# Rows of each block written straight from per-dimension transposes, copies that read whole rows, one load for the first layer-0 tiles

### What does this kernel compute?

```python
e = jnp.stack([tbl_f[ids[:, f]] for f in range(39)], axis=1)        # (2048, 39, 16)
for idx, (W, b) in enumerate(params):                               # W: (39, fields of xk, 128)
    z = relu(jnp.einsum('bhd,bkd,hks->bsd', x0, xk, W) + b[None, :, None])
    if idx != n_layers - 1:
        xk = z[:, :64, :]; direct.append(z[:, 64:, :])
    else:
        direct.append(z)
logit = jnp.sum(jnp.concatenate(direct, axis=1), axis=-1)           # (2048, 256)
h = relu(concat([logit, dense_ctx]) @ W_top1 + b_top1)
h = relu(h @ W_top2 + b_top2)
y = h @ W_top3
```

### What was edited?

The fields of one column are now transposed by themselves: 4 transposes, one for each dimension, with the 39 fields of that dimension (every 16th element of `emb`) as the stationary operand, so that `side` holds 39 rows of 512, the layout of `rows_dram`. This is done once in each column, at step 0, two columns ahead, for columns 2 to 63; columns 0 and 1 are transposed at the start, column 1 into the bank `y[1]`. ScalarE copies 39 partitions, and two transfers write the 60 rows to `rows_dram`. `scratch` and the ordering transfer are gone; `copies` are read from `rows_dram` in runs of 20 whole rows. `x_rot` of column 0 comes in one load. The top network's parts move to other steps, and 22 instead of 24 lookups of block 1 are made ahead of the loop.

```diff
-TOP_AT = (5 * STEPS + 2, 5 * STEPS + 5, 6 * STEPS + 3, 6 * STEPS + 6, 6 * STEPS + 9)
+X_AT = 0
+TOP_AT = (5 * STEPS + 4, 5 * STEPS + 7, 6 * STEPS + 4, 6 * STEPS + 7, 7 * STEPS + 4)
-SIDES = sorted([(at, "x", n, i) for n in range(1, BT) for i, at in enumerate(x_steps(n))]
+SIDES = sorted([((g - 2) * STEPS + X_AT, "x", g, 0) for g in range(2, SLOTS)]
-EARLY = 24
+EARLY = 22
-        x_t = sb("x_t", [128, X_BLOCKS, 128])
+        x_t = sb("x_t", [128, C])
...
-            def x_to_scratch(n):
-                sp.wait_ge(side_read, side_count("x", n, 1))
-                to = scratch[n]
-                ...
-            def order_rows(n):
-                sp.wait_ge(x_out, (n + 1) * 16 * X_WRITES)
-                sp.dma_start(rows_dram[n].rearrange("q r c -> r q c"), by_block(n)).then_inc(rows_out, 16)
+            def write_rows(g):
+                sp.wait_ge(side_read, side_count("x", g, 0))
+                x = x_of(g)
+                to = rows_dram[g // 4, g % 4]
+                sp.dma_start(to[0:F0], x[0:F0]).then_inc(rows_out, 16)
+                sp.dma_start(to[F0:X_ROWS], x[0:X_ROWS - F0]).then_inc(rows_out, 16)
             def copy_rows(n, q):
+                sp.wait_ge(rows_out, (4 * n + q + 1) * 32)
                 for a in range(2):
-                    half = by_block(n)[a * T12:(a + 1) * T12, q].unsqueeze(0).to_broadcast([COPIES, T12, C])
-                    to = copies[n, q, a * COPIES:(a + 1) * COPIES].rearrange("k (t c) -> k t c", c=C)
-                    sp.dma_start(to, half).then_inc(copies_out[q], 16)
+                    half = rows_dram[n, q, a * T12:(a + 1) * T12].rearrange("r c -> (r c)")
+                    sp.dma_start(copies[n, q, a * COPIES:(a + 1) * COPIES],
+                                 half.unsqueeze(0).to_broadcast([COPIES, T12 * C])).then_inc(copies_out[q], 16)
...
-            x_to_scratch(0)
+            write_rows(0)
             load_ids(2)
-            sp.wait_ge(x_out, 16 * X_WRITES)
+            sp.wait_ge(rows_out, 32)
             load_rep(0)
-            for i in range(3):
-                load_first_rot(i)
+            load_rot(0)
             copy_rows(0, 0)
             for c in range(4):
                 load_x(0, c)
-            order_rows(0)
+            write_rows(1)
             copy_rows(0, 1)
...
-            def x_side(n, i, place):
-                if n > 0 and i == 0:
-                    act.wait_ge(x_out, n * 16 * X_WRITES)
+            def x_side(g, place):
+                if g > 1:
+                    act.wait_ge(rows_out, g * 32)
                 act.wait_ge(side_ready, place)
-                ...
+                bank = y[1] if g == 1 else side
+                nc.scalar.activation(x_of(g)[0:F0], bank[0:F0], ACT.Copy).then_inc(side_read, 1)
...
-                for b in range(X_BLOCKS - 1) if i == 0 else [X_BLOCKS - 1]:
-                    rows = min(128, F0 * D - b * 128)
-                    col = b * 128 if i == 0 else 0
-                    ins = nc.tensor.transpose(side[0:rows, col:col + 128], emb[:, n % 2, b * 128:b * 128 + rows], ident[:])
+                bank = y[1] if g == 1 else side
+                for e in range(DQ):
+                    fields = emb[:, n % 2].rearrange("p (f d) -> p d f", d=D)[:, q * DQ + e]
+                    ins = nc.tensor.transpose(bank[0:F0, e * 128:(e + 1) * 128], fields, ident[:])
                 ins.then_inc(side_ready, 1)
```

More of the change, by code:

```diff
@@ L43 @@
 X_ROWS = F0 + 3 * T0
-X_BLOCKS = -(-F0 * D // 128)
-X_REST = F0 * D - 128 * (X_BLOCKS - 1)
-X_WRITES = 4
 COPIES = 8
-TOP_AT = (5 * STEPS + 2, 5 * STEPS + 5, 6 * STEPS + 3, 6 * STEPS + 6, 6 * STEPS + 9)
+X_AT = 0
+TOP_AT = (5 * STEPS + 4, 5 * STEPS + 7, 6 * STEPS + 4, 6 * STEPS + 7, 7 * STEPS + 4)
 SIDE_LAG = 2
@@ L98, in instance @@
     return sum(has_chunk(s) for s in range(t + 1) if s % STEPS in LAST.values()) - 1
-def x_steps(n):
-    return 4 * STEPS * n - 2 * STEPS - 3, 4 * STEPS * n - 2 * STEPS
-SIDES = sorted([(at, "x", n, i) for n in range(1, BT) for i, at in enumerate(x_steps(n))]
+SIDES = sorted([((g - 2) * STEPS + X_AT, "x", g, 0) for g in range(2, SLOTS)]
                + [(4 * STEPS * n + at, "top", n, i) for n in range(BT) for i, at in enumerate(TOP_AT)])
@@ L113, in side_count @@
 def side_count(kind, n, i):
-    if kind == "x" and n == 0:
-        return i + 1
+    if kind == "x" and n < 2:
+        return n + 1
     return next(place for place, *rest in SIDE_OF.values() if rest == [kind, n, i])
 LOOKUPS_IN_STEP = (1, 2, 1, 0, 1, 1, 1, 1, 1, 1, 0)
-EARLY = 24
+EARLY = 22
 def lookup_steps(n):
     if n == 1:
-        return [max(f - EARLY, 0) for f in range(F0)]
-    begin, end = x_steps(n - 1)[0] - 4, x_steps(n)[0] - 4
+        late = [t for t in range(FIRST[1], 2 * STEPS - 3) for _ in range(2 if t >= STEPS and t % STEPS in (0, 1, 2, 4, 6) else 1)]
+        return [0] * EARLY + late[:F0 - EARLY]
+    begin, end = (4 * n - 6) * STEPS - 4, (4 * n - 2) * STEPS - 4
     return [t for t in range(begin, end) for _ in range(LOOKUPS_IN_STEP[t % STEPS])][:F0]
@@ L197, in build @@
         stage0 = [f[:, 0:T0 * S].rearrange("p (t s) -> p t s", s=S) for f in flat0]
-        scratch = nc.dram_tensor("scratch", (BT, X_ROWS * D, 128), FP32, kind="Internal").ap()
         rows_dram = nc.dram_tensor("rows_dram", (BT, DQ, X_ROWS, C), FP32, kind="Internal").ap()
@@ L212, in build @@
         low_weights = sem("low_weights")
-        x_out = sem("x_out")
         rows_out = sem("rows_out")
@@ L216, in build @@
         rep_in = sem("rep_in")
-        first_rot_in = [sem(f"first_rot_in{i}") for i in range(3)]
         rot_in = sem("rot_in")
@@ L239, in build, with x_of @@
         block = ctx.enter_context(nc.Block())
+        def x_of(g):
+            return direct["01"] if g == 1 else x_t
         def x_tiles(g, c):
@@ L271, in load_rep @@
                     sp.wait_ge(x0_ready, g)
[L272 to L277, removed]
-                sp.dma_start(x_rep[0:3 * F0], rows.unsqueeze(1).to_broadcast([F0, 3, C])).then_inc(rep_in, 16)
[L280 to L287, removed]
+                rows = rows_dram[g // 4, g % 4, 0:F0]
+                sp.dma_start(x_rep[0:3 * F0], rows.unsqueeze(1).to_broadcast([F0, 3, C])).then_inc(rep_in, 16)
             def load_rot(g):
-                sp.wait_ge(mult_s, chunks((g - 1) * STEPS + LAST[0]))
+                if g > 0:
+                    sp.wait_ge(mult_s, chunks((g - 1) * STEPS + LAST[0]))
                 rows = rows_dram[g // 4, g % 4]
@@ L348, in _ @@
                     load_rot(g + 1)
-                if g % 4 == 2 and g + 2 < SLOTS:
+                if g + 2 < SLOTS:
+                    write_rows(g + 2)
                     n = (g + 2) // 4
-                    x_to_scratch(n)
-                    if n + 2 < BT:
+                    if g % 4 == 2 and n + 2 < BT:
                         load_ids(n + 2)
@@ L362, in _ @@
                 if g + 2 < SLOTS:
[L363 to L366, removed]
+                    copy_rows((g + 2) // 4, (g + 2) % 4)
             sp.wait_ge(y_free, 16 * BT)
@@ L419, in _ @@
                         pool.wait_ge(ids_in[n % 2], (n // 2 + 1) * 16)
-                        pool.wait_ge(side_ready, side_count("x", n - 2, 1))
+                        pool.wait_ge(side_ready, side_count("x", 4 * n - 5, 0))
                 if has_chunk(t) and CHUNKS[t % STEPS][3]:
@@ L524, in _ @@
             act.wait_ge(pads, 1)
-            x_side(0, 0, 1)
-            x_side(0, 1, 2)
+            x_side(0, 1)
+            x_side(1, 2)
             copy_x0(0)
@@ L541, in _ @@
                     if kind == "x":
-                        x_side(n, i, place)
+                        x_side(n, place)
                     else:
@@ L559, in multiply @@
                 if layer == 0:
[L560 to L563, removed]
+                    if t % STEPS == 0:
+                        dve.wait_ge(rot_in, (g + 1) * 16)
                     dve.wait_ge(x0_ready, g + 1)
@@ L629, in _, with x_side @@
         def _(pe):
-            def x_side(n, i, place):
-                if place > 1:
+            def x_side(g, place):
+                n, q = g // 4, g % 4
+                if place > 2:
                     pe.wait_ge(side_read, place - 1)
-                if i == 0:
+                if q == 0 or g < 2:
                     pe.wait_ge(gathered[n % 2], (n // 2 + 1) * 16 * F0)
-                for b in range(X_BLOCKS - 1) if i == 0 else [X_BLOCKS - 1]:
-                    rows = min(128, F0 * D - b * 128)
-                    col = b * 128 if i == 0 else 0
-                    ins = nc.tensor.transpose(side[0:rows, col:col + 128], emb[:, n % 2, b * 128:b * 128 + rows], ident[:])
+                bank = y[1] if g == 1 else side
+                for e in range(DQ):
+                    fields = emb[:, n % 2].rearrange("p (f d) -> p d f", d=D)[:, q * DQ + e]
+                    ins = nc.tensor.transpose(bank[0:F0, e * 128:(e + 1) * 128], fields, ident[:])
                 ins.then_inc(side_ready, 1)
```

### What does the profiler show before the change?

The page is one execution under the profiler, slowest core; times in us unless marked ns, Lnnn a source line. Parts: engine busy times, 40 slices in busy tenths (PEclk is TensorE's granted clock), DMA queues, the critical chain, the costliest instruction groups (busy, mean ns, idle before and its releaser), DMA issues.

```text
span 2549.0 us, 26634 instructions
## 1 busy us (share of the span) xinstructions
PE 2407.9 (94%) x8848; PEld 1575.7 (62%) x8848; DVE 2324.0 (91%) x1749; ACT 1430.8 (56%) x1689; POOL 2050.8 (80%) x1812
## 2 busy tenths in 40 slices
PE   0499999999999999999999999999999999999998
PEld 0265666666666566666666666666666657566665
DVE  1399999999999999999999999999999999999996
ACT  1155555556565565565555555555656556556554
POOL 7578888888888888888888888888888888866654
PEclk9899999999999999999999999999999999999998
DMA  3888888988988888988988988898898898888771
GB/s 94 203 211 226 205 226 209 221 217 215 225 203 221 213 208 217 221 218 209 224 213 213 227 203 225 210 221 214 218 224 206 226 220 205 215 221 216 205 174 42
DMA packets 120823, 527.95 MB, mean 207 GB/s; under 512 B 21390, under 2 KB 47134, under 8 KB 80289
## 3 DMA queue, kind: packets, MB, share of 16 engines
q1 hardware_dynamic: 100684, 521.08, 80.9%
q0 software_dynamic: 19968, 5.15, 2.6%
q10 hardware_dynamic: 32, 0.01, 0.0%
HBM read 518.29 MB, written 57.68 MB: 226 GB/s over the span
## 4 chain that ended last, share of the span: by engine, by line
PE 51%; DVE 30%; issue 11%; DMA 6%; POOL 2%; SPq 1%; ACT 0%; DVEq 0%; POOLq 0%; ACTq 0%
PE z L675 19%; DVE prod L578 17%; DVE low L594 11%; PE z L691 10%; PE z L685 9%; PE z L684 9%; DMA xs<-copies 4%; DVE pp L586 2%; POOL emb L372 1%; PE side L656 1%; DMA rows_dram<-scratch 1%; PE side L650 1%; PE side L652 1%; PE side L651 1%; DMA x_rot<-rows_dram 1%
## 5 line engine op out<-in xcount | busy, mean ns | idle before, releaser
L385 POOL TENSOR_TENSOR low<-prod,high 128x512 fp32r<-128x512 f32 x1024 | 1298.3, 1291 | 339.5 <-ACT high L509 321.9
L513 ACT ACTIVATE high<-pp 128x1024 fp32r<-128x1024 f32 x512 | 525.5, 1026 | 497.0 <-DVE pp L586 494.1
L509 ACT ACTIVATE high<-prod 128x1024 fp32r<-128x1024 f32 x512 | 541.9, 1058 | 345.0 <-DVE prod L578 335.2
L372 POOL DMA_INDIRECT emb<-in_tbl,ids_sb x624 | 594.8, 953 | 134.8 <-issue 101.8
L594 DVE TENSOR_TENSOR low<-pp,high 128x1024 fp32r<-128x1024 f32 x512 | 623.2, 1217 | 2.2 <-ACT high L513 2.2
L578 DVE TENSOR_TENSOR prod<-xa,y 128x1536 f32<-128x1536 f32 x256 | 447.7, 1749 | 99.3 <-PE z L675 82.3
L684 PE MATMUL z<-high,w1h 128*128 128x512 f32 x1024 | 514.2, 502 | 1.8 <-ACT high L509 1.8
L684 PE MATMUL z<-high,w2h 128*128 128x512 f32 x1024 | 507.0, 495 | 0.0
L578 DVE TENSOR_TENSOR prod<-xs,y 128x1536 f32<-128x1536 f32 x256 | 447.4, 1747 | 8.9 <-DMA xs<-copies 8.8
L675 PE MATMUL z<-prod,w0f 128*128 128x512 f32 x896 | 401.0, 596 | 18.5 <-DVE prod L578 18.5
L685 PE MATMUL z<-high,w1l 128*128 128x512 f32 x1024 | 403.7, 394 | 0.0
(11 more groups left out here) (46 smaller groups left out, 1778.0 us busy)
## 6 DMA issues: line engine op xcount, KB each, us to landing
xa<-copies SPq DMA_DIRECT2D x128, 1280.0 KB, 16.8
xs<-copies SPq DMA_DIRECT2D x128, 1280.0 KB, 10.8
x_rot<-rows_dram SPq DMA_DIRECT2D x63, 1638.0 KB
copies<-scratch SPq DMA_DIRECT2D x128, 320.0 KB
x_rep<-rows_dram SPq DMA_DIRECT2D x63, 234.0 KB
emb<-in_tbl,ids_sb POOLq DMA_INDIRECT x624
rows_dram<-scratch SPq DMA_DIRECT2D x16, 480.0 KB, 22.3
scratch<-x_t SPq DMA_DIRECT2D x16, 256.0 KB, 8.4
```

The costliest lines, as they stand in the source:

```text
L372: nc.gpsimd.indirect_dma_start(emb[:, n % 2, f * D:(f + 1) * D], None, tables[f], bass.IndirectOffsetOnAxis(ids_sb[:, n % 2, f:f + 1], 0)) ...
L385: ins = nc.gpsimd.tensor_tensor(low[:, k % RING_L, i], prod[:, k % RING_S, nf + i], high[:, k % RING_H, i].bitcast(FP32), ALU.subtract)
L509: nc.scalar.activation(high[:, k % RING_H, 0:np_], prod[:, k % RING_S, nf:nf + np_], ACT.Copy).then_inc(high_p, 1)
L513: nc.scalar.activation(high[:, k % RING_H, np_:np_ + nd], pp[:, 0:nd], ACT.Copy).then_inc(high_d, 1)
```

### How long did it take before?

| what | value |
|---|---|
| median of 3 runs | 2548.77 us |
| the profiled execution: time, span | 2550.8 us, 2549.0 us |
| granted TensorE clock, mean | 0.992 of full speed |
| TensorE matmul busy | 2407.9 us, 94% |
| VectorE busy | 2324.0 us, 91% |
| GpSimd busy | 2050.8 us, 80% |
| ScalarE busy | 1430.8 us, 56% |
| queue of SyncE's transfers | 521.08 MB, 80.9% of the 16 engines' span |
| issues of the first `xs` load of five columns in a row | 1127.65, 1165.18, 1202.72, 1240.92, 1278.46 us |
| `x_rot` of column 0, seven loads: issued; first multiply waiting for them starts | 60.46 us on; 71.93 us |
| first multiply with `xa` of column 0 starts | 90.28 us |

### What was expected?

The prediction took a VectorE-TensorE loop through step 0 to bound the steady columns, and queued transfers the start. It summed 2549 + 18 (longer columns) - 6 (shorter start) = 2561 us, range 2550 to 2571.

### What happened to the run time?

About level: a run takes 0.21% more time than it did.

The median went from 2550.04 to 2557.89 us (16 runs each); the ratio is 1.0021 with a 95% interval of 1.0012 to 1.003, about +5.4 us on 2550. The medians themselves lie 7.9 us apart (1.0031), just above that interval, so the size is known only as 5 to 8 us. The kernel is slower by 0.2 to 0.3%, far less than the longer columns alone would cost.

What follows compares the result with a forecast made beforehand.

Steps and rivals of the forecast that it cites:

- +18 us for longer columns: Steady part: four transposes ahead of step 0 add 0.43 us in 62 columns, +26.7 us, less 8 us in TensorE-bound columns.
- -6 us for a shorter start: Start: one x_rot load instead of seven and larger runs in the copies bring the xa and xs loads forward, -6 us.
- a loop of VectorE and TensorE: Steady columns: VectorE waits for TensorE's step 0 behind layer 1's last low part; TensorE work just ahead lengthens the column.
- Taking 8 us off for the columns that TensorE bounds anyway: Columns with two top-network parts grow to 38.1 us only, plain ones to 37.96; about 0.54 off in each of 15 groups.
- the ordering transfer's 24.69 us mostly queued behind the loads: Start: the ordering transfer mostly queued behind 5.1 MB of xa and xs loads; column 1's small write will queue there too.
- The way to a faster kernel: Start shortens by 20 us without queueing, transposes fall in TensorE's waits at half price: 2540 us; faster by over 0.2%: 0.09.
- the DMA work saved in the steady part buys nothing: Steady part: saved DMA work gains nothing, since VectorE hardly waits for transfers there.

### Why the direction was right and the size wrong

The forecast was +12 us: +18 us for longer columns, -6 us for a shorter start. The median, 2557.9 us, lies in the range given for the time (2550 to 2571 us); what was off is the sum's second term.

**The measured +5.4 us is a longer column, about two thirds of it paid back by a shorter start.** TensorE's four new transposes stand just ahead of layer 0's first contraction, for which VectorE waits once in a column. That wait went from 1.28 to 1.67 us, and the plain column from 37.53 to 37.96 us; columns 1 to 63 took 16.7 and 17.4 us more in two traces. Moving the transposes one step earlier, with the same work, brought the column back to 37.53 us and took columns 1 to 63 from 2360.06 to 2340.39 us, and the kernel to 2536.9 us, 0.5% faster than before the change (2546.9 us on that chip). This step of the prediction, a loop of VectorE and TensorE that any TensorE work ahead of step 0 lengthens, held, and so did its size: 0.43 us a column, +18 us in all against +16.7 and +17.4.

**Taking 8 us off for the columns that TensorE bounds anyway** held too. The column that holds the top network's first parts was 38.20 us before and is 38.10 us now (forecast 38.1), while the plain ones grew.

**The start was the term that failed: -6 us forecast, -11.6 and -10.1 us in two traces** (column 1's `xs` issue at 131.64 and 133.18 us, 143.24 before). With it and the measured columns the sum is +5 and +7 us in place of +12. I had put the gain down to one `x_rot` load in place of seven and to longer runs in the copies. Neither is it, so the 6 us that were forecast came largely by another cause, and more came with them. With seven loads put back alone `copies`, on which the big loads of column 0 wait, landed at 71.89 us (81.16 before the change), within the 69.28 to 72.08 us of three traces with one load, and the kernel took 2557.1 us. With column 0's rows in runs of 2 KB and 2.5 KB apart they landed at 72.64 us. With the same runs 8 KB apart, as before the change, they landed at 78.86 us, the DMA engines moved 150 instead of 203 GB/s from 60 to 72 us, and the kernel took 2562.7 instead of 2557.3 us; column 1's `xs` issue came at 142.66 us there and at 134.89 us with the rows 2.5 KB apart. So the start shortened mainly because the rows of a column no longer lie 8 KB apart in DRAM; that is 6 to 8 of the 10 to 12 us. All else in the change, but for the seven loads, is in the kernel with 142.66 us too, and left only 0.6 us to the 143.24 us of before. The last 2 to 3 us, from 134.89 to 133.18 and 131.64 us, would be the single load and the longer runs; they lie within the scatter, since a third trace with the single load and the long runs had 134.95 us.

The Trainium skill (DMA: Bandwidth & Descriptors, section Latency and other measured facts, row on the HBM row pitch) tells of slow copies at large power-of-two pitches, with 207 GB/s at 512 KiB and less only from 2 MiB on, and advises to pad the pitch or to lay tiles out contiguously. The advice to lay things out contiguously agrees with these runs; the sizes do not cover them, since here 8 KB against 2.5 KB, with runs of 2 KB, already made 150 against 203 GB/s.

**That the ordering transfer's 24.69 us mostly queued behind the loads** held: a write of 120 KB in its place landed 23.98 us after its issue, and ahead of the loads it landed after 10.3 us. Writing it ahead of the loads gave 2553.4 us, 3.8 us less than the kernel with seven loads and 5.4 us less than one run of the changed kernel on that chip; column 1 then waited for `x_rot` behind the same 5.1 MB. The gain that this waiting write kept from showing is therefore small, 2 to 5 us.

**The way to a faster kernel, 2540 us with writes that do not queue and transposes at half price,** did not come: the write queued for 23.98 us, and the transposes cost their full 0.43 us in plain columns. Nearly that time was reached, at 2536.9 us, once they stood one step earlier.

**That the DMA work saved in the steady part buys nothing** was nearly right: VectorE's waits for `xs` went from 5.7 to 2.2 and 3.3 us.

**A term that was missing:** column 1 took 39.67 us in one trace and 39.60 in the other, 2.0 more than before, of which 0.43 are transposes. In it GpSimd makes lookups in pairs between its low parts, and three times a lookup and the low part behind it stand on the chain of waits; that these are the other 1.6 us is argued, not tested.

**The scatter.** The end of the span took 59.0 us in one trace of the changed kernel and 62.9 in the other, with the granted clock at 0.90 and at 0.50 in the last 11 us; the kernel before had 62.4 us at 0.50. The end was this short in one other kernel only, and there too at the higher clock (59.1 us at 0.89). The first trace therefore shows +1.7 us in the span, the second +7.9; the ratio of the runs lies between.

### What carries over to other kernels?

When two engines wait for each other once in a round, find the place in the round where the wait ends and keep small extra work away from it: the same four transposes cost 20 us at one step and nothing that these traces show one step earlier. When a kernel's start is a chain of transfers, compare what the DMA engines move while the same transfers are under way before counting issues: it was the distance of the rows in DRAM, not the count of loads, that set the landing. And if a shared queue carries large loads, try the small write that others wait for ahead of them; here it gave some 4 us.

### What did the hardware show that I had not expected?

- Reads of rows of 2 KB that start 8 KB apart were slow: 150 GB/s from 60 to 72 us against 203 at 2.5 KB, at DMA shares of 0.88 and 0.75; from the issue of `x_rep` to the landing of `copies` the same transfers took 20.9 and 15.3 us. The lookups that ran meanwhile suffered as well: the packets of the software queue took 25.8% of the engines' time between 58 and 82 us at 8 KB (576 packets) and 9.7% at 2.5 KB (463 packets), 29.4% before the change (624). Why 8 KB is worse, and whether another distance or another place in DRAM would be, was not tried; the writes of these rows were 8 KB apart as well.
- TensorE's clock was at 0.50 to 0.57 between 80 and 100 us in all kernels where it had nothing to do there, and at 0.91 in the kernel whose first `xa` product came at 80.47 us; the start's contractions then ran mostly at the upper level (2.4 GHz), and column 1 still waited for a transfer.
